# Scores and router products as extra columns of the GNN projection in a fused GNN and mixture-of-experts kernel

## The edit

W is turned by 16 transposes on TensorE (`turn_w`), and 16 products of turned W with a matrix of 11 columns (`times_columns`) give three score columns and eight router columns of W, which stand ahead of W in `wg`. The projection then yields them with h, and eight more columns hold the input's own router products; the two halves have 271 and 264 columns instead of 257. A fifth, fp32r product with a selecting matrix adds the bias in each half. Three halves are projected before the counting and seven between its batches. The leaky score is one VectorE operation, max(s_dst + 0.8 s_src, 0.2 s_dst), after which ScalarE takes the exponential. The router's logits come out of the aggregation, so that `turn2` and `route` are dropped. The second normalisation moves from VectorE to ScalarE, and the first two splits of W2 to earlier places in both programs. The edge keys are made ahead of the statistics, in two operations less; three blocks' statistics stand between one-hot batches; the last block is aggregated half by half. The diff, cut to its core:

```diff
-LATE_H = (20, 40)
-EARLY_AGG = (140,) * NB
-BUSY_START = 15
-SMALL_AFTER = 6
-WEIGH = {12: (0, 1), 13: (2,), 14: (3,)}
+PROJECT_AT = {0: ((1, 0),), 1: ((2, 0),), 2: ((3, 0),), 3: ((4, 0),), 4: ((2, 1),), 5: ((3, 1),), 6: ((4, 1),)}
+SPREAD_AT = 4
+EARLY_AGG = (145,) * NB
+BUSY_START = 9
+LATE_STATS = (2, 3, 4)
+SMALL_AFTER = 7
+LEAKY_AT = {10: (0,), 11: (1,), 12: (2, 3), 13: (4,)}
+WEIGH = {14: (0, 1, 2), 15: (3, 4)}
...
+SD, SS_HIGH, SS_LOW, LOGIT, ONE, H0 = 0, 1, 2, 3, 3 + NE, 4 + NE
+HW0 = H0 + HALF
+BASE_L = HW0 + HALF
...
-            for b0, b1 in ((0, 1), (1, 2), (2, 3), (3, 5)):
-                pool.wait_ge(var_ready, b1)
-                nb = b1 - b0
-                nc.gpsimd.tensor_scalar(shift1[:, b0:b1], mv[:, b0:b1, 0], -1.0, None, ALU.mult)
-                link(nc.gpsimd.tensor_scalar(vare[:, b0:b1], mv[:, b0:b1, 1], EPS, None, ALU.add))
-                link(nc.gpsimd.tensor_tensor(rstd1[:, b0:b1], vare[:, b0:b1], minus_half[:, :].to_broadcast([BP, nb]),
-                                             ALU.pow))
...
+            def inv_std(b):
+                pool.wait_ge(var_ready, b + 1)
+                link(nc.gpsimd.tensor_tensor(rstd1[:, b:b + 1], vare[:, 0, b:b + 1], minus_half[:, :], ALU.pow))
+                nc.gpsimd.tensor_scalar(shift1[:, 0, b:b + 1], mv[:, b, 0:1], rstd1[:, b:b + 1], -1.0, ALU.mult,
+                                        ALU.mult).then_inc(rstd_ready, 1)
...
+            def build_columns():
+                pool.wait_ge(cols_copied, 1)
+                nc.gpsimd.tensor_copy(cat[:, :, SD], a_dst)
+                nc.gpsimd.tensor_scalar(cat[:, :, SS_HIGH], a_src, 1.0 - SLOPE, None, ALU.mult)
+                nc.gpsimd.tensor_scalar(cat[:, :, SS_LOW], a_src, SLOPE, None, ALU.mult).then_inc(cat_made, 1)
...
-            def relu_08z(k):
-                act.wait_ge(s_low_ready, k + 1)
-                nc.scalar.activation(wexp[:, k, 0:N], sd_low[:, :], ACT.Relu, bias=s_rest[:, k:k + 1],
-                                     scale=(1.0 - SLOPE) / SLOPE).then_inc(relu_z, 1)
...
+            high_w2(0)
+            high_w2(1)
...
+            def normalise_row(b):
+                act.wait_ge(shift_ready, b + 1)
+                nc.scalar.activation(xn[:, b, :], rows[:, b, 0:D], ACT.Identity, bias=shift1[:, 1, b:b + 1],
+                                     scale=rows[:, b, RSTD:RSTD + 1]).then_inc(xn2_ready, 1)
...
+            make_keys()
+            dve.wait_ge(x_tail_loaded, 16)
+            block_stats(0)
+            dve.wait_ge(wr_summed, 1)
+            dve.wait_ge(wr_loaded, 16)
+            nc.vector.scalar_tensor_tensor(cat[:, :, LOGIT:LOGIT + NE], wr_ps.unsqueeze(1).to_broadcast([128, KB, NE]),
+                                           1.0 / D, wr_sb[:, :, :], ALU.mult, ALU.subtract).then_inc(wr_centred, 1)
+            block_stats(1)
             dve.wait_ge(keys_copied, 1)
             dve.wait_ge(consts_made, BANDS)
-            link(nc.vector.tensor_tensor(keyrel[:, :], keyT[:, 1, :], shift[:, :], ALU.subtract))
-            for s, t in enumerate((keyT[:, 0, :], keyrel[:, :])):
-                ins = nc.vector.tensor_copy(key_d[:, s, :, :], t.unsqueeze(2).to_broadcast([128, NCH, 2]))
-            link(ins)
+            nc.vector.tensor_tensor(key_d[:, 1, :, :], keyT[:, 1, :].unsqueeze(2).to_broadcast([128, NCH, 2]),
+                                    shift[:, :].unsqueeze(2).to_broadcast([128, NCH, 2]),
+                                    ALU.subtract).then_inc(key_d_made, 1)
+            dve.wait_ge(key_d_made, 1)
+            dve.wait_ge(src_paired, 1)
...
+            def leaky(k):
+                dve.wait_ge(sd_ready, 2)
+                nc.vector.scalar_tensor_tensor(wexp[:, k, 0:N], sd_all, hx[:, k, SS_HIGH:SS_HIGH + 1], sd_low[:, :],
+                                               ALU.add, ALU.max).then_inc(leaky_made, 1)
...
+                pair, rden = agg_pair[b % 2], den[:, b % 2, 1:2]
+                if b < NB - 1:
+                    dve.wait_ge(agg_done, b + 1)
+                    invert_den(b)
+                    halves = rows[:, b, 0:D].rearrange("p (t n) -> p t n", t=2)
+                    nc.vector.scalar_tensor_tensor(halves, pair[0:BP, :, AGG0:AGG0 + HALF], rden, halves, ALU.mult,
+                                                   ALU.add).then_inc(x2_ready, 1)
...
+                nc.vector.scalar_tensor_tensor(raw[:, b, :], pair[0:BP, 0, 0:NE], rden, base_l[:, b, :], ALU.mult,
+                                               ALU.add).then_inc(raw_ready, 1)
...
-            def normalise_row(b):
-                nc.vector.tensor_scalar(xn[:, b, :], rows[:, b, 0:D], rows[:, b, MEAN:MEAN + 1],
-                                        rows[:, b, RSTD:RSTD + 1], ALU.subtract, ALU.mult).then_inc(xn2_ready, 1)
...
+            split_w2(0)
             dve.wait_ge(consts_made, ORDER)
-            dve.wait_ge(minus_wr_ready, 1)
+            dve.wait_ge(minus_br_made, 1)
+            dve.wait_ge(base_scaled, 1)
...
+            def turn_w(j):
+                for k in range(2):
+                    pe.wait_ge(wg_loaded[k], 16)
+                if j >= 2:
+                    pe.wait_ge(w_turn_copied, j - 1)
+                for k in range(KB):
+                    last = nc.tensor.transpose(w_turn_bank[j % 2][:, k * 128:(k + 1) * 128],
+                                               wg[:, k, H0 + j * 128:H0 + (j + 1) * 128], ident[:, :])
+                last.then_inc(w_turned, 1)
+            def times_columns():
+                pe.wait_ge(w_turn_copied, KB)
+                pe.wait_ge(cat_made, 1)
+                pe.wait_ge(wr_centred, 1)
+                for k in range(KB):
+                    for j in range(KB):
+                        last = nc.tensor.matmul(wx_ps[:, k * NCAT:(k + 1) * NCAT], w_turn[:, j, k * 128:(k + 1) * 128],
+                                                cat[:, j, :], start=(j == 0), stop=(j == KB - 1), skip_group_check=True)
+                last.then_inc(wx_done, 1)
...
             def project(i):
                 b, t = HALVES[i]
+                at = slice(0, HW0) if t == 0 else slice(HW0, HXW)
+                to = h_bank[i % 3][0:BP, 0:at.stop - at.start]
+                pe.wait_ge(xnT_ready, b + 1)
                 if i >= 3:
                     pe.wait_ge(h_copied, i - 2)
-                if i < NB:
-                    pe.wait_ge(xnT_ready, b + 1)
+                elif i == 0:
+                    pe.wait_ge(bias_rounded, 1)
+                    pe.wait_ge(cat_b_made, 1)
+                elif t == 0:
+                    pe.wait_ge(wx_copied, 1)
                 for k in range(KB):
-                    if i == 0:
-                        pe.wait_ge(wg_loaded[k // 2], 16)
-                    if i == 2 and k == 0:
-                        pe.wait_ge(wa_ready, 3)
-                    last = nc.tensor.matmul(h_bank[i % 3][0:BP, 0:HH], xnT[:, k, b * BP:(b + 1) * BP],
-                                            wg[:, k, t * HH:(t + 1) * HH], start=(k == 0), stop=(k == KB - 1))
-                last.then_inc(h_done, 1)
+                    nc.tensor.matmul(to, xnT[:, k, b * BP:(b + 1) * BP], wg[:, k, at], start=(k == 0), stop=False)
+                if i == 0:
+                    pe.wait_ge(bias_split, 1)
+                    pe.wait_ge(consts_made, SELECT)
+                nc.tensor.matmul(to, select[:, :], bias_r[:, at], start=False, stop=True).then_inc(h_done, 1)
...
-            for i in range(7):
-                project(i)
-            pe.wait_ge(small_loaded, 48)
-            nc.tensor.transpose(b1_ps, b1_row[:, :], ident[0:NE * KB, 0:NE * KB])
-            pe.wait_ge(bad_made, 1)
-            nc.tensor.matmul(bad_sum, bad[:, :], ones_f[:, 0:1], start=True, stop=True, skip_group_check=True)
-            for k in range(KB):
-                last = nc.tensor.matmul(wr_ps, ones_f[:, 0:BP], wr_sb[:, k, :], start=(k == 0), stop=(k == KB - 1),
+            turn_keys()
+            sum_wr()
+            turn_columns()
+            turn_x(0)
+            for j in range(2):
+                turn_w(j)
+            turn_x(1)
+            sum_consts()
+            for j in range(2, KB):
+                turn_w(j)
+            turn_x(2)
+            project(0)
+            times_columns()
+            project(1)
+            turn_x(3)
+            pe.wait_ge(bad_made, 2)
+            pe.wait_ge(wx_copied, 1)
+            for t in range(2):
+                last = nc.tensor.matmul(bad_sum, ones_f[:, 0:1], bad[:, t:t + 1], start=(t == 0), stop=(t == 1),
                                         skip_group_check=True)
-            last.then_inc(small_summed, 1)
-            repeat_sdst()
-            project(7)
+            last.then_inc(bad_summed, 1)
+            project(2)
+            turn_x(4)
...
+            def multiply_half(b, k, t):
+                to = agg_pair[b % 2][0:BP, 0, 0:AGG0 + HALF] if t == 0 else agg_pair[b % 2][0:BP, 1, AGG0:AGG0 + HALF]
```

(187 more changed lines are left out.)

352 lines of the change are left out of this document (169 added, 183 removed).

## The computation

```python
xn = layernorm(x)
h = xn @ W + b_w                                   # 625 x 512
s_dst, s_src = h @ a[:512], h @ a[512:]
e = leaky_relu(s_dst[dst] + s_src[src] + b_a, 0.2)
w = exp(e); alpha = w / segment_sum(w, dst)[dst]
x = x + segment_sum(alpha[:, None] * h[src], dst)
xn = layernorm(x)
probs = softmax(xn @ Wr + br)                      # 8 experts
idx, G = argmax(probs), max(probs)
x = x + G * (relu(xn @ W1[idx] + b1[idx]) @ W2[idx] + b2[idx])
```

## Where the time went without the edit

| | |
|---|---|
| median of 3 runs | 164.17 us (163.28 to 164.54) |
| the profiled execution | 163.07 us, span 161.2 us |
| mean granted TensorE clock | 0.935 |
| busy: PE / PEld / DVE / ACT / POOL | 138.3 / 121.8 / 122.3 / 56.7 / 67.1 us |

### Its profile

The page is one execution under the profiler, slowest core; times in us unless marked ns, Lnnn a source line. Parts: engine busy times, 40 slices in busy tenths (PEclk is TensorE's granted clock), DMA queues, the critical chain, the costliest instruction groups (busy, mean ns, idle before and its releaser), DMA issues.

```text
span 161.2 us, 2693 instructions
## 1 busy us (share of the span) xinstructions
PE 138.3 (86%) x981; PEld 121.8 (76%) x981; DVE 122.3 (76%) x256; ACT 56.7 (35%) x109; POOL 67.1 (42%) x95
## 2 busy tenths in 40 slices
PE   6942699999943579999999999999999999999940
PEld 6821578888833458788888998998998989989720
DVE  0499999966999980858878853599999998795710
ACT  1352754449630000011201022954562746537000
POOL 6428945999999000014245232000135237062040
PEclk9997599999998558999999999999999999999995
DMA  4999999999500000390211211197999999620011
GB/s 130 275 341 368 261 320 387 383 388 387 203 0 0 0 4 0 130 390 0 68 25 42 64 36 50 49 298 238 327 298 377 284 384 318 243 75 22 4 35 48
DMA packets 15303, 29.23 MB, mean 181 GB/s; under 512 B 2542, under 2 KB 2886, under 8 KB 15158
## 3 DMA queue, kind: packets, MB, share of 16 engines
q1 hardware_dynamic: 12962, 25.61, 46.7%
q0 software_dynamic: 1760, 2.58, 5.3%
q10 hardware_dynamic: 564, 0.82, 1.9%
HBM read 24.30 MB, written 5.51 MB: 185 GB/s over the span
## 4 chain that ended last, share of the span: by engine, by line
PE 69%; DVE 15%; ACT 4%; DMA 3%; issue 2%; POOL 2%; ACTq 1%; DVEq 0%; POOLq 0%
PE pb L1194 18%; PE pb L991 8%; DVE ring_xs L703 7%; PE pb L1070 7%; PE pb L1071 7%; PE pb L1147 6%; PE pb L1215 5%; PE pb L1217 5%; PE pb L1216 5%; DMA edge_i<-in_dst_dram 3%; PE pb L1116 3%; PE pb L1181 2%; DVE wt_fill L713 2%; PE pb L1107 1%; ACT wexp_xsT L545 1%
## 5 line engine op out<-in xcount | busy, mean ns | idle before, releaser
L465 POOL DMA_INDIRECT out_dram<-ring_xs x8 | 15.5, 1932 | 42.6 <-DVE ring_xs L895 42.6
L703 DVE TENSOR_TENSOR ring_xs<-iota_b,key_d 128x1280 bf16<-128x1280 bf16 (+3 forms) x32 | 31.4, 1041 | 0.0
L1194 PEld LDWEIGHTS pb<-wexp_xsT,w_sb 128*128 128x128 f32 x256 | 29.6, 192 | 1.1 <-issue 0.6
L1194 PE MATMUL pb<-wexp_xsT,w_sb 128*128 128x128 f32 x256 | 29.8, 275 | 0.5 <-DVE flags L842 0.5
L889 DVE TENSOR_TENSOR w_lo<-w_sb,w_hi 128x2048 fp32r<-128x2048 f32 x8 | 18.3, 2286 | 4.6 <-ACT w_hi L615 4.6
L615 ACT CAST w_hi<-w_sb 128x2048 fp32r<-128x2048 f32 x8 | 15.2, 1903 | 12.2 <-PE pb L1217 12.2
L991 PE MATMUL pb<-wg,xnT 128*125 128x257 f32 x80 | 19.0, 390 | 0.1
L1041 PE MATMUL pb<-ring_xs 128*128 128x120 bf16 (+7 forms) x193 | 11.8, 219 | 7.2 <-DVE ring_xs L703 5.7
L1041 PEld LDWEIGHTS pb<-ring_xs 128*128 128x128 bf16 x193 | 10.3, 104 | 9.0 <-DVE ring_xs L703 6.7
L991 PEld LDWEIGHTS pb<-wg,xnT 128*125 128x125 f32 x80 | 15.1, 194 | 2.7 <-issue 0.4
L1070 PE MATMUL pb<-hx,wt_fill 125*125 125x257 f32 x50 | 16.7, 417 | 0.1
(11 more groups left out here) (134 smaller groups left out, 241.3 us busy)
## 6 DMA issues: line engine op xcount, KB each, us to landing
w_sb<-in_L_ffn_W_dram SPq DMA_DIRECT2D x16, 1024.0 KB, 11.6
xs_dram<-wt_fill SPq DMA_DIRECT2D x1, 2068.0 KB, 12.4
ring_xs<-xs_dram SPq DMA_DIRECT2D x8, 258.5 KB, 4.7
ring_xs<-in_L_ffn_b_dram SPq DMA_DIRECT2D x1, 2048.0 KB, 6.7
rows<-in_x_dram SPq DMA_DIRECT2D x5, 224.0 KB, 5.0
wg<-in_L_gnn_W_dram SPq DMA_DIRECT2D x2, 512.0 KB, 8.9
a_bc<-in_L_gnn_a_dram ACTq DMA_DIRECT2D x1, 512.0 KB, 7.9
bw_bc<-in_L_gnn_b_w_dram SPq DMA_DIRECT2D x1, 256.0 KB, 9.6
```

Source lines behind the costliest of these rows:

```text
L465: pool.indirect_dma_start(out=out, out_offset=bass.IndirectOffsetOnAxis(ap=xs[:, e, TOK:TOK + 1].bitcast(U32), axis=0), in_=xs[:, e, 0:D], ...
L703: ins = nc.vector.tensor_tensor(to[:, :, c0:c0 + w].rearrange("p c (w t) -> p c w t", t=2), iota_b[:, 0:w].rearrange("p (w t) -> p w t", t ...
L1194: last = nc.tensor.matmul(to, w1_sb[:, e % WBUF, k, f * 128:(f + 1) * 128], xsT[:, e % 2, k, :], start=(k == 0), stop=(k == KB - 1))
```

## A guess before measuring

TensorE was taken to bound the kernel where the change acts. The terms 1.5 + 1.5 + 6.3 - 1.5 + 1.3 gave a gain of 9.1 us, so 155 us was predicted, between 149 and 160.5.

## Measured

The kernel now needs 9.9% more time.

The changed kernel takes 180.49 us in the median (179.26 to 182.41) against 163.82 us before: slower by 9.9%, ratio 1.0989 with a 95% interval of 1.0890 to 1.1088. Ratios and intervals here leave out executions that took over 1.5% longer than the fastest of the same kernel. Its profiled execution took 179.72 us, with a span of 177.9 us where the kernel before had 161.2 us, and a mean granted TensorE clock of 0.886 instead of 0.935.

What follows compares the result with a forecast made beforehand.

Steps and rivals of the forecast that it cites:

- The forecast that the counting starts at about 33 us: Opening on TensorE: five halves leave, transposes, narrow products and waits on ScalarE's copies join; counting estimated to start about 33 us.
- The way to a slower kernel: Longer low-clock opening delays counting to about 40 us, VectorE binds aggregation, kernel ends about 167 us; slower given 0.07.
- The counting stretch, forecast at 23.5 us: Before aggregation: seven halves 13.3 us, spreading scores 1.2, counting products 9; aggregation begins near 56.5 us, barely 1.5 earlier.
- VectorE's relief: Counting stretch: VectorE's saving stays hidden, because its ring of 8 waits for a counting interleaved with projection.
- The first aggregation at the high clock: Start of the aggregation: TensorE is busy beforehand, so the first pairs should run at the high clock, gaining 1.5 us.
- The transposes and router products taken out of the aggregation: Aggregation: a transposed block (0.43 us) and its router product (0.83 us) go five times, 6.3 us off TensorE's path.
- VectorE takes over as the limit: Aggregation: VectorE, 84% busy, loses less than TensorE; with a 2.3 us W2 split ahead, 1.5 us counted back.
- Another 1.3 us from the tail: After the last block: turn and route go, waits for statistics, choice and slots remain; 1.3 us gained.
- The experts stay as they are: Experts' stretch at the kernel's end: no change in time expected.

## Afterwards

### Why the prediction was wrong

**The main cause of the measured outcome is the opening: TensorE waits for chains over the other engines and then works at half its clock.** Up to the counting it now idles for 19.3 us, where the kernel before idles for 8.4 us, and a half of the projection takes 3.3 to 3.5 us, where each of five halves took 1.8 us. Putting the same operations into another order on GpSimd and ScalarE took the kernel from 180.5 to 170.9 us, and dummy products in TensorE's idle times on top took it to 168.5 us: 12.0 of the 16.7 us lost. The other part is the new work on turned W: with it left out as well, the kernel took 163.8 us, level with the kernel before. The two parts overlap, and the division holds for this sequence alone: with nothing but the work on turned W left out the kernel took 169.8 us, 10.7 us less, because ScalarE's copies of turned W stand in the same chain.

The forecast was a gain of 9.1 us and the outcome a loss of 16.7 us. Of the 25.8 us between them about 17.6 lie ahead of the counting, 2.7 in the counting stretch and 5.3 behind it.

- *The forecast that the counting starts at about 33 us.* This is the step that failed. It started at 50.6 us. I named "sixteen transposes, sixteen narrow products and waits on ScalarE's copies" and gave all of it a place in one estimate, with no price of its own for any of them. The page of before had TensorE's granted clock down to 5 tenths in this kernel already, from 14 to 20 us, behind a wait of 2.7 us for the same input, and I carried over the projection's price of the high clock. Worse, I followed ScalarE's program and not GpSimd's: block 2's 1/std stood behind a bias split that waits for ScalarE's bias, which stands behind its copies of turned W, so that a statistic ready at 18.6 us reached TensorE at 29.8 us. I also left out that TensorE's new program waits 4.1 us for the edge keys and 2.7 us for the router's weights ahead of the first block of x; no run tried another place for these. Even with the new order, the dummies and no work on turned W the counting started at 35.2 us, still behind the forecast.
- *The way to a slower kernel.* The mechanism I named (a longer opening at a low clock, between waits on ScalarE) is what happened; its size was off. I put the start of the counting at 40 us and the kernel at 167 us, and gave slower a chance of 0.07. The measured start is 10.6 us later still. That VectorE would bind the aggregation fully is only in part what happened: TensorE waits 4.0 us for it there.
- *The counting stretch, forecast at 23.5 us.* It took 26.2 us: a half takes 1.86 us and its bias product 0.31 us, together 2.17 us and not 1.9; spreading the scores takes 1.65 us and not 1.2. (The halves have 268 and 264 columns in the trace, not 271 and 264.) That VectorE's relief is hidden here was right: its one-hots took 24.7 us instead of 31.4, and it then waited 9.1 us for ring places.
- *The first aggregation at the high clock, forecast to give 1.5 us.* Right: the first block of ten products took 4.5 us, from its start to the next instruction, where it took 6.3 us before, with a clock of 0.70.
- *The transposes and router products taken out of the aggregation, forecast to give 6.3 us, of which 1.5 come back.* They are gone, but nothing of it is left. From the end of the first block's products to the end of the last one's it is 25.5 us, and it was 25.2 us with four transposed blocks and their router products in it, 5.0 us. TensorE now waits there for VectorE (1.1, 1.1 and 1.8 us). The block after the first two waits ran at a lower clock (6.0 us instead of 4.65), which it did not do in every run with these waits. And ten products take 4.5 us instead of 4.35, as the logits ride along as columns (265 instead of 257 or 258, 3% more of both). The direction (VectorE takes over as the limit, and the W2 split ahead of its first block costs) was right: with the split moved back the stretch to the experts was 3.4 us shorter, 2.3 us of it at the same clock.
- *Another 1.3 us from the tail.* The sum counts this saving twice: the fifth block's transposes and products, 1.3 us, stand in the tail and are in the 6.3 us already. From the last aggregation to the experts it is 10.6 us instead of 11.5, so the tail gave 0.9 us.
- *The experts stay as they are.* Right: 60.4 us and 60.3 us.

### What to carry to other kernels

When work moves into a kernel's opening, list for every first use of a result what stands ahead of its producer in that engine's own program, on all engines, GpSimd too: with three small operations of GpSimd taken out from behind a wait that they did not need, and ScalarE's operations behind them moved up, the same work took 9.6 us less, more than the 6.3 us that the transposes and router products taken out of the aggregation had cost. Price TensorE's work behind a wait at the clock that the trace grants behind such waits, not at that of the busy stretch. And a saving on an engine that sets the pace counts only up to the next engine's own time per block: read that from the rows before it is added up, and count each piece of work in one stretch only.

### What the runs showed of the hardware

The granted clock fell during or right behind the narrow products although TensorE counted as busy. In the run with the other order on GpSimd and ScalarE and with dummy products, three stretches follow each other: a projection, the 16 products of 11 columns with turned W, and a projection:

```profile
25.50:27.80 2.30, 2.30 (x13) 1.61 (x11) 2.30 (x3) 0.65 (x1) 1.95 (x3) 1.00 1.05 409
27.80:31.70 3.90, 3.90 (x34) 3.90 (x33) 3.21 (x5) 0.00 (x0) 0.00 (x0) 0.92 1.05 409
31.70:35.30 3.60, 3.60 (x10) 2.49 (x10) 0.00 (x0) 0.96 (x3) 0.83 (x3) 0.61 1.05 407
```

TensorE is busy all the time, yet the second projection took 3.40 us and the first 1.95 us. The same fall stands in the profiles of the changed kernel (0.93, then 0.60), of the new order alone (0.83, then 0.50) and of the run with the late split of W2 (0.66, then 0.59); where the narrow products were left out, with order and dummies, the clock stayed at 1.00 and the second projection took 2.04 us. In the profile of the dummies alone it stayed at 1.00 behind them and fell only at the third projection, behind 1.2 us of idle time. So the narrow products may be the reason, but it is not shown: no run put wider products in their place, and in one profile of five the clock stayed up behind them.

Executions of one kernel on one chip also differ: with the dummies alone they took from 172.4 to 182.2 us, with mean clocks of 0.962 and 0.897. The mean clock does not order the times elsewhere: the changed kernel took 179.26 us at 0.887 and 181.25 us at 0.945, so it does not settle what the difference comes from. The Trainium skill, "TensorE: Matmul & The Clock Gate", Part 1, says that the number of products which run cold varies between runs of the same kernel; it calls the penalty of that ramp under 1% of a typical span. The two executions here differ by 5.7%; only the faster one has a trace, so how much of that is a clock that fell again between the waits is not shown.
